# Moving four residual additions from ScalarE and adding transfers to VectorE, and reordering ScalarE's later units

**Profile.** How to read it: one execution, slowest core, us unless ns; L and a number is a source line. 1 busy time by engine, 2 the same in 40 slices (tenths; PEclk the granted TensorE clock), 3 DMA queues, 4 the chain that set the end, 5 groups by cost and what they waited for, 6 DMA issues and landing times.

```text
span 231.3 us, 3233 instructions; the slowest of 8 cores (227.9 to 231.3 us)
## 1 busy us (share of the span) xinstructions
PE 195.2 (84%) x1122; PEld 111.4 (48%) x1122; DVE 197.4 (85%) x303; ACT 143.9 (62%) x152; POOL 168.9 (73%) x157
## 2 busy tenths in 40 slices
PE   0003979999998897999979899986999999999994
PEld 0002555453544353465968588442545454555441
DVE  4898899996697896899899999988879999999901
ACT  8428696998798839699554557742593635453230
POOL 8593099983999999389699998673939597886000
PEclk9999999999999999999999999997999999999999
DMA  5999989899999980000001000001010001102011
GB/s 84 307 331 316 342 255 287 212 245 282 323 303 334 310 222 4 1 3 0 3 0 48 0 0 3 0 5 41 3 48 0 0 3 45 44 1 92 3 45 45
DMA packets 14660, 26.56 MB, mean 115 GB/s; under 512 B 2864, under 2 KB 3888, under 8 KB 14128
## 3 DMA queue, kind: packets, MB, share of 16 engines
q1 hardware_dynamic: 13488, 24.19, 33.6%
q0 software_dynamic: 1152, 2.10, 4.9%
HBM read 22.09 MB, written 2.10 MB: 105 GB/s over the span
## 4 chain that ended last, share of the span: by engine, by line
PE 38%; DVE 17%; DMA 16%; ACT 10%; POOL 9%; issue 6%; SPq 1%; ACTq 0%; DVEq 0%; POOLq 0%
DMA area<-ctx 13%; PE acc L1078 9%; PE acc L1080 8%; PE acc L1079 8%; POOL leaf L363 8%; DVE leaf L782 7%; PE acc L1043 5%; DVE st L817 4%; DMA xs<-x 4%; ACT area L495 4%; PE tp L967 3%; PE tp L974 2%; ACT unread L519 2%; ACT leaf L453 2%; POOL q_area L399 2%
## 5 line engine op out<-in xcount | busy, mean ns | idle before, releaser
L363 POOL TENSOR_SCALAR leaf<-b,lutd,lut 128x1024 f32<-128x1024 uint8 x113 | 136.8, 1431 | 26.6 <-DVE leaf L782 23.5
L782 DVE COPY_PREDICATED leaf<-mk,leaf 128x1024 f32<-128x1024 uint8 (+2 forms) x120 | 143.4, 1239 | 11.3 <-POOL leaf L363 4.8
L1043 PE MATMUL acc<-area,q_area 128*128 128x512 f16 x256 | 62.0, 387 | 1.5 <-ACT area L495 1.4
L1043 PEld LDWEIGHTS acc<-area,q_area 128*128 128x128 f16 x256 | 25.0, 99 | 31.0 <-ACT area L495 3.2
L495 ACT ACTIVATE area<-area,par,der 128x2048 uint8<-128x2048 f32 x16 | 33.4, 2094 | 7.4 <-DMA area<-ctx 7.4
L1078 PE MATMUL acc<-area 128*128 128x512 f16 x64 | 24.3, 379 | 0.0
L1080 PE MATMUL acc<-area 128*128 128x512 f16 x64 | 24.3, 379 | 0.0
L1079 PE MATMUL acc<-area 128*128 128x512 f16 x64 | 24.2, 379 | 0.0
L524 ACT ACTIVATE area<-tp 128x1024 f16<-128x1024 f32 (+2 forms) x10 | 8.5, 852 | 21.1 <-PE tp L967 21.1
L453 ACT ACTIVATE leaf<-b,lut,lutd 128x1024 f32<-128x1024 uint8 x15 | 17.8, 1237 | 4.1 <-DVE b L748 2.8
L938 PE MATMUL acc<-ident,area 128*128 128x128 f16 x32 | 3.1, 266 | 18.8 <-ACT area L466 18.8
(11 more groups left out here) (124 smaller groups left out, 270.0 us busy)
## 6 DMA issues: line engine op xcount, KB each, us to landing
area<-ctx SPq DMA_DIRECT2D x16, 1024.0 KB, 12.9
xs<-x SPq DMA_DIRECT2D x4, 1024.0 KB, 13.3
xs<-wT_lower POOLq DMA_DIRECT2D x8, 256.0 KB, 9.2
out<-q_area SPq DMA_DIRECT2D x8, 256.0 KB, 2.0
qw<-planes SPq DMA_DIRECT2D x4, 256.0 KB, 8.6
lut<-lut SPq DMA_DIRECT2D x1, 64.0 KB, 4.0
par<-par SPq DMA_DIRECT2D x1, 3.0 KB, 2.9
bia<-bias SPq DMA_DIRECT2D x1, 4.0 KB, 15.1
```

The source lines that it names most:

```text
L363: G.tensor_scalar(leaf[:, i] if i else first_leaf(n), b0_bytes(n), lutd[:, n // 2, i:i + 1], lut[:, n // 2, 2 * i:2 * i + 1], ALU.mult, AL ...
L782: V.copy_predicated(L[dst][:, part], mk_bytes[:, bit - 1, part], L[src][:, part]).then_inc(selected, 1)
L1043: last = T.matmul(bank(c, t), q1T[:, t, k], q2[:, c % 2, k], start=k == 0, stop=k == KT - 1)
```

**Old kernel.**

| what | value |
|---|---|
| median time of 3 runs | 232.97 us (232.93 to 236.58) |
| the profiled execution | 233.12 us; span of the slowest core (3) 231.3 us, of the others 227.9 to 229.4 us |
| busy | TensorE 195.2 us, VectorE 197.4, GpSimd 168.9, ScalarE 143.9 |
| TensorE idle by window | 40 to 90 us: about 4; 150 to 160: 2.9; 180 to 200: 0 |
| GpSimd idle | 9.43 us from 19.7 to 29.1 us |
| adding DMAs (queue q0) | 2.10 MB, 4.9% of 16 DMA engines' span |
| last context piece | issued 73.95 us, landed 86.8 us |
| VectorE ends unit 14 / TensorE wants it | 208.3 us / 211.3 us |
| one VectorE addition of a 128x512 chunk | 0.75 us and 0.08 us for its sum |
| granted TensorE clock | 0.91 in 150:160, 0.92 in 160:170, 1.00 around them |

**Reference program.**

```python
def fake_quant(v, s, z):
    return (clip(round(v / s + z), 0, 255) - z) * s

x = x + tanh(g_xattn) * (fake_quant(layernorm(x)) @ fake_quant(ctx))   # 1024 x 2048 @ 2048 x 2048, per batch
n = layernorm(x)
w_l, w_h = dequant_kbit(qweight, lut4, 4), dequant_kbit(qweight, lut8, 8)   # bit planes -> table entries
y = where(norm(n) > 64, n @ w_h.T, n @ w_l.T) + bias    # the kernel makes the 4-bit weights
x = x + tanh(g_ffn) * y
```

**Modification.** Chunk 1's four results are added by VectorE (`x1_add`) in place of `x1_scale` and `x1_land`; the staging area shrinks from eight to four slots, and the scratch for GpSimd's DMA descriptors grows from 1024 to 8192 bytes. GpSimd makes leaf 0 of the units 1, 2 and 3 before its first `scale`. On ScalarE the context scaling (0, 3) moves ahead of `r_high`, `root(5)` ahead of `w_high(4)`, and from unit 8 on a written list replaces `unit_step`; for units 8 and 9 the leaves and `w_high` or `w_low` stand ahead of the copies.

```diff
-ROWS_AFTER = {(6, 1): (0, 1), (6, 2): (2, 3), (7, 2): (4, 5, 6, 7)}
+ROWS_AFTER = {(6, 1): (0, 1), (6, 2): (2, 3), (7, 1): (4, 5, 6, 7)}
-STAGES = 8
-LANDED = tuple((c, t) for c in range(2) for t in range(NT))
+STAGES = 4
+LANDED = tuple((0, t) for t in range(NT))
-LAND_AFTER = {(2, 3): ((0, 0), (0, 1)), (2, 5): ((0, 2), (0, 3)), (3, 2): ((1, 0), (1, 1)), (4, 4): ((1, 2), (1, 3))}
-OUT_ADD_BEFORE = {11: 0, 12: 1, 14: 2, 15: 3}
+LAND_AFTER = {(2, 5): ((0, 0), (0, 1)), (2, 6): ((0, 2), (0, 3))}
+OUT_ADD_BEFORE = {11: 0, 12: 1, 13: 2, 14: 3, 15: 4}
...
+FIRST_LEAVES_AHEAD = (1, 2, 3)
...
 def pool_leaves(n):
-    return [i for i, _ in LEAF_ORDER if i not in act_leaves(n)]
+    return [i for i, _ in LEAF_ORDER if i not in act_leaves(n) and not (i == 0 and n in FIRST_LEAVES_AHEAD)]
...
-                    if (n, a) == (1, 0):
-                        scale(NT - 1)
...
             zero_points()
+            for n in FIRST_LEAVES_AHEAD:
+                leaf_made(n, 0)
+            scale(NT - 1)
...
-                for i in act_leaves(n)[::-1]:
+                for i in act_leaves(n):
...
             ctx_scale(0, 2)
+            ctx_scale(0, 3)
             r_high()
-            ctx_scale(0, 3)
             r_low()
...
             w_high(0)
-            x1_scale(1, 0)
-            x1_scale(1, 1)
             w_low(0)
...
-            x1_scale(1, 2)
-            x1_scale(1, 3)
...
+            root(5, slice(2, 4))
             w_high(4)
-            root(5, slice(2, 4))
...
             w_low(7)
+            leaves(10)
+            w_high(8)
             x1_copy(4)
             x1_copy(5)
-            for n in range(2 * PAIRED, LAST - 1):
-                unit_step(n)
+            w_low(8)
+            leaves(11)
+            y_scale(2)
+            x1_copy(6)
+            x1_copy(7)
+            w_high(9)
+            w_low(9)
+            leaves(12)
+            y_scale(3)
+            w_high(10)
+            w_low(10)
+            leaves(13)
+            w_high(11)
+            w_low(11)
+            y_scale(4)
+            leaves(14)
+            w_high(12)
+            w_low(12)
+            y_scale(5)
+            leaves(15)
+            w_high(13)
+            w_low(13)
...
-            some(14)
+            some(6)
+            x1_chunk(1, PAIRS[0])
+            some(6)
+            x1_chunk(1, PAIRS[1])
+            some(4)
             x1_chunk(2, PAIRS[0])
...
             mean_n(PAIRS[1])
-            some(2)
+            some(1)
             normal_n(5, PAIRS[1], lambda: None)
...
                     elif c and tiles[0] == 0:
-                        pe.wait_ge(x1_scaled, scaled_nth(1, 1 + 2 * (c - 2)))
+                        pe.wait_ge(x1_added, added_nth(1, 1 + 2 * (c - 2)))
...
-    nc = bacc.Bacc("TRN2", target_bir_lowering=False, num_devices=CORES, dynamic_dma_scratch_size=1024)
+    nc = bacc.Bacc("TRN2", target_bir_lowering=False, num_devices=CORES, dynamic_dma_scratch_size=8192)
```

More of the change, by code:

```diff
@@ L76 @@
 X1_AFTER = {4: (4, 5), 5: (6, 7)}
-X1_OUT_AFTER = {8: (6, 7)}
-EARLY = 12
-Y_AFTER = {6: 0, 7: 1, 9: 2, 10: 3, 12: 4, 13: 5}
+OUTS_BY_POOL = 6
 NSCALE = 1024.0
@@ L94, in pool_leaves @@
 def pool_leaves(n):
-    return [i for i, _ in LEAF_ORDER if i not in act_leaves(n)]
+    return [i for i, _ in LEAF_ORDER if i not in act_leaves(n) and not (i == 0 and n in FIRST_LEAVES_AHEAD)]
 def act_made(n, i):
-    return sum(len(act_leaves(m)) for m in range(n)) + act_leaves(n)[::-1].index(i) + 1
+    return sum(len(act_leaves(m)) for m in range(n)) + act_leaves(n).index(i) + 1
+POOL_ORDER = ([(0, i) for i in pool_leaves(0)] + [(n, 0) for n in FIRST_LEAVES_AHEAD] +
+              [(n, i) for n in range(1, UNITS) for i in pool_leaves(n)])
 def pool_made(n, i):
-    return sum(len(pool_leaves(m)) for m in range(n)) + pool_leaves(n).index(i) + 1
+    return POOL_ORDER.index((n, i)) + 1
 class Count:
@@ L152, in build @@
         wT_lower = sb("wT_lower", [P, OT // 2, KT, 2, P], F16)
-        stage = wT_lower[:, 2:4].rearrange("p o k e m -> p (o k e m)").bitcast(F32).rearrange("p (s n) -> p s n", s=STAGES)
+        stage = wT_lower[:, 3:4].rearrange("p o k e m -> p (o k e m)").bitcast(F32).rearrange("p (s n) -> p s n", s=STAGES)
         leaf = sb("leaf", [P, LEAVES, UI], F32)
@@ L331, in _ @@
             for o in range(OT):
-                if o < len(Y_AFTER):
+                if o < OUTS_BY_POOL:
                     sp.wait_ge(y_ready, o + 1)
                 else:
-                    sp.wait_ge(y_last, o - len(Y_AFTER) + 1)
+                    sp.wait_ge(y_last, o - OUTS_BY_POOL + 1)
                 sp.dma_start(out[o * P:(o + 1) * P, :], o_st[:, o % 2]).then_inc(out_done[o % 2], 16)
@@ L430, in _ @@
                 leaves(n)
-            for o in range(len(OUT_ADD_BEFORE), len(Y_AFTER)):
+            for o in range(len(OUT_ADD_BEFORE), OUTS_BY_POOL):
                 out_add(o)
@@ L528, in w_low @@
                 A.activation(w_blocks(n, v, 1), w_banks(v), ACT.Copy).then_inc(w_out, (v.stop - v.start) // 2)
[L530 to L542, removed]
             def y_scale(o):
@@ L853, in known_sums @@
                 for t in range(NT):
-                    a = step(V.bn_aggr(mv_part[:, t], st1[:, t, 0:2].rearrange("p a n -> p (a n)")))
+                    a = step(V.bn_aggr(mv_part[:, t], st1[:, t, 0:1].rearrange("p a n -> p (a n)")))
                 after(a)
-                step(V.tensor_scalar(sums[:, :, CH], mv_part[:, :, 0], 2.0 * NC, None, ALU.mult))
+                step(V.tensor_scalar(sums[:, :, CH], mv_part[:, :, 0], float(NC), None, ALU.mult))
             def mean_n(pair):
@@ L861, in mean_n @@
                 dve.wait_ge(x1_added, added_nth(CH - 1, pair[-1]))
-                dve.wait_ge(x1_scaled, scaled_nth(1, pair[-1]))
+                dve.wait_ge(x1_scaled, len(LANDED))
                 after(step(V.tensor_reduce(lnp[:, SUM, t], sums[:, t, :], AX.X, ALU.add)))
@@ L916, in _ @@
                 pass
-            for o in range(len(Y_AFTER), OT):
+            for o in range(OUTS_BY_POOL, OT):
                 dve.wait_ge(f_done, o + 1)
```

**Outcome.** Faster: a run takes 4.5% less time than it did.

The changed kernel took 222.77 us (median of 5 runs, 222.15 to 227.43) against 232.93 us for the kernel before (5 runs). The ratio is 0.9554 with a 95% interval of 0.9529 to 0.9579: 4.5% faster, 10.2 us between the medians. (In the profiled one core 7 starts to scale x at 32.18 us and core 3 at 28.64 us.) Core 3 was also the core shown before, at 231.3 us.

The account below looks back on a forecast made before the run. TensorE was taken to set the end, with VectorE close behind. Its gains, 3.5 + 2.9 + 1.7 = 8.1 us, less one microsecond for the other cores, gave 226.0 us, with 222.5 to 229.5 us in 8 of 10 cases.

Parts of the forecast that it names:

- Halving the adding transfers returns time to the context loads, and TensorE's waits for scaled context shrink.: First stretch, to 93 us: about 5.7 us of transfer time returns to context loads; TensorE's 1.9 and 1.4 us waits shrink.
- The four additions cost VectorE 3.3 us.: First stretch, to 93 us: VectorE gets four more additions of about 0.83 us each, 3.3 us.
- VectorE comes out of the second layer norm about 3.5 us earlier, and TensorE follows.: First stretch, to 93 us: VectorE gains about 3.5 us; TensorE follows, its 1.3 us wait for normalized rows hanging on that chain.
- GpSimd's leaves in idle time and fewer transfers take away the 3.90 us wait.: First stretch: three leaves made between 19.7 and 29.1 us and four fewer transfers end VectorE's 3.90 us wait for a leaf.
- ScalarE's order costs TensorE 2.9 us and another 1.7 us by the clock.: Second stretch, 150 to 170 us: TensorE's 2.9 us wait and 1.7 us lost to the lower clock both go.
- 7.9 us had been forecast: Both stretches: VectorE can follow TensorE, gaining 3.5 + 1.83 + 2.59 = 7.9 us, with about 3 us of slack before unit 14.
- The other cores have less to gain, so take off one microsecond.: Whole kernel: the other cores end about 2 us before this one, so one microsecond is taken off the gain.
- both halves: TensorE's forecast gains: 3.5 us in the first stretch, to 93 us; 2.9 and 1.7 us in the second, 150 to 170 us.
- The rival: Context loads stay limited by memory shared among cores; additions delay VectorE's layer norms 3.3 us, end 236 us; no separate chance.

**Why the prediction was right, and which terms were too small.**

The forecast was faster by over 2%, 226.0 us with a range of 222.5 to 229.5 us. The time was 222.77 us: inside, at the lower edge. The gain was 10.2 us by the kernel timed before the forecast (232.97 us), where 7.0 had been forecast.

**The main cause** is TensorE's waiting in two stretches, with about equal shares: for context loads before 90 us, and for a copy of ScalarE near 155 us with the lower clock behind it. With ScalarE's later list alone the kernel took 227.63 us, with everything but that list 227.77 us, and the ratios multiply to 0.957 where the whole gave 0.9554. In the first half the adding transfers of chunk 1 are the largest part: with chunk 1 back on them the changed kernel took 227.53 us, and with four more such transfers and no work for ScalarE 228.88 us. How large depends on the core. On the slowest core they make nearly all of that half; by the median span of all cores (225.15 us with the later list alone, 222.75 us with all but chunk 1's move, 220.2 us with everything) they make 2.5 of 5.0 us. Of the other 2.5 us the three leaves ahead account for about 1 us, the larger descriptor scratch alone gained nothing, and the rest isn't split.

**"Halving the adding transfers returns time to the context loads, and TensorE's waits for scaled context shrink."** Right. These waits fell from 3.3 us to 1.1 us on core 3. The median time of a context load from issue to landing fell from 12.2 to 12.9 us over the eight cores to 10.2 to 10.9 us, and with four more transfers it was 12.4 to 13.6 us. ScalarE then stood idle for up to 4.62 us until a context piece landed, and TensorE waited 4.38 us in one place. The Trainium skill (DMA: Bandwidth & Descriptors, Queues, rings and completion order) says that each DMA engine goes round between its queue rows packet by packet; the later landing of context loads beside adding transfers agrees with that.

**"The four additions cost VectorE 3.3 us."** They start about 0.66 us apart, 2.6 us in all: the read of the sum, counted as 0.08 us each, lies under the next instruction. VectorE, which had waited 8.4 us in six places between 51 and 93 us, lost all these waits.

**"VectorE comes out of the second layer norm about 3.5 us earlier, and TensorE follows."** The mechanism was right, the size too small: TensorE was 4.6 us earlier at its first row transposition, and 5.9 us earlier at that of row block 4, where its old wait of 1.3 us for normalized rows ended. The 3.5 us had no sum behind it: the two waits named for VectorE, 3.90 and 1.88 us, less 3.3 us for the additions give 2.5 us. What TensorE regained on core 3 can be read from its own idle time between 30 and 130 us, 7.6 us before and 2.9 us after, which is 4.7 of the 5.9 us. Another 0.45 us is that core 3 began to scale x at 28.64 and not at 29.09 us, which isn't shown to come from the change. The rest isn't split.

**"GpSimd's leaves in idle time and fewer transfers take away the 3.90 us wait."** The wait did go, but was worth nothing by itself. With the larger descriptor scratch alone it fell to 0.30 us, and VectorE then waited 7.68 us for TensorE's chunk 2; the time was 233.37 against 233.03 us. Without the leaves ahead the changed kernel took 223.86 us, 1.1 us more, at the edge of what was measured.

**"ScalarE's order costs TensorE 2.9 us and another 1.7 us by the clock."** Right. The wait fell to 0.4 us and the clock of these windows from 0.91 and 0.92 to 1.00. The price of the clock can be read from the changed kernel with the old later list: behind the same wait of 2.9 us, cores whose mean clock was 0.992 or less took 225.25 us, the others 223.65 us, 1.6 us apart. The list alone brought 5.4 us where 2.9 and 1.7 give 4.6 us; on core 3, 5.1 us came behind 112 us. The rest isn't split further here. VectorE ended its last selection 9.5 us earlier on core 3, where 7.9 us had been forecast, and didn't hold TensorE up.

**"The other cores have less to gain, so take off one microsecond."** The reason was right: core 3 gained 10.9 us, and the other three cores of its die 7.4 to 9.2 us. But all of them then ended together, so that almost nothing had to be taken off; the kernel's median time fell by 10.2 us. Before, the spans of the profiled execution lay between 227.9 and 231.3 us; in three executions of the changed kernel all cores lay between 219.7 and 221.0 us. With one of the two causes left the cores still differ within an execution, by 1.8 to 3.5 us with the later list alone and by 2.1 to 2.7 us with everything but that list; with four more transfers they lay between 222.1 and 227.1 us. Taking away both the waits for context loads and the clock that drops on some cores pulls the slowest in. So the forecast was 3.2 us short because both halves were sized too small, 3.5 for 5.9 us and 4.6 for 5.1 us, and by part of the microsecond taken off.

The rival, that TensorE doesn't move and the additions push VectorE to 236 us, didn't come true: VectorE had the idle time for them.

**What to carry to other kernels.**

Where loads feed the bounding engine, transfers inside the chip are not free because their issuer has time: an addition of 0.66 us on an engine with idle time was cheaper than a 256 KB adding DMA beside 1 MB loads. In an engine's fixed list, put what the bounding engine waits for ahead of what only later steps read; a short wait is paid twice when the clock falls after it. And with several cores, judge a change by the slowest: removing a wait that varies between cores gains more there than on a typical core, here 10.2 us in the time and 9.3 us in the median span (229.5 to 220.2 us).

**What the runs showed of the hardware.**

- With the descriptor scratch at 1024 bytes GpSimd stood still for 3.5 us ahead of the fourth 256 KB adding transfer; with 8192 bytes the third and fourth were issued back to back (2.42 us for both), and the kernel was no faster (233.37 against 233.03 us).
- With four 256 KB adding transfers beside the 1 MB loads the median time of a load from issue to landing was 10.2 to 10.9 us over the cores of the changed kernel; with eight it was 11.8 to 13.6 us over those of four kernels, the one before among them.
- Behind the same wait of 2.9 us TensorE's granted clock fell on four cores of the kernel before, in the windows from 150 to 170 us, and stayed at 1.00 there on the other four. On core 3, seven matmuls of 512 columns then started 0.43 us apart, and 0.22 us apart after them: the levels of 1.2 and 2.4 GHz. The Trainium skill (TensorE: Matmul & The Clock Gate, Part 1: The HAM clock gate) says that idleness takes the array to 1.2 GHz and activity back to 2.4; these rows agree.
- More adding transfers change not only the mean span but how far the eight cores, which run the same program, lie apart: at most 0.8 us within each of three executions of the changed kernel, 3.1 to 5.0 us within each of four with four more transfers.
